# Weighted sums two batches behind in the cross attention of a four-layer Perceiver, and no identity matmuls in layer 0's feed-forward

### What is the reference?

```python
# layer 2: cross attention with a bias per head, query and key
q, k, v = proj(layernorm(x), Wq), proj(ctx, Wk), proj(ctx, Wv)
att = softmax(q @ k.T / sqrt(8) + fside)        # (32, 16, 32, 257)
out = (att @ v) @ Wo
# layer 3: the same without the bias per key, with biases in the projections
scores = (q @ k.T) / sqrt(8); attn = softmax(scores); ctx = attn @ v; out = ctx @ Wo.T + bo
# layer 0, feed-forward: one shared expert and 8 routed ones, the top 2 gates of each token
h = silu(x @ W1[e]) * (x @ W3[e]); y += weight[e] * (h @ W2[e])
```

### What was edited?

In both cross attentions the weighted sums and the tail of batch k-2, in place of k-1, are done in step k, so a second buffer for the turned probabilities comes in. The queries are spread over 8 head slots in place of 16, and each pair of groups reads the same slots, so the spread tensor has 256 columns in place of 512. GpSimd spreads the next queries ahead of the tail. Several waits of ScalarE and VectorE on their own last instruction are gone; the dependences that need them are waited for elsewhere. In layer 0's feed-forward the five identity matmuls are gone, the activation table is prepared ahead, and VectorE makes the first hidden product ahead of the expert weights.

```diff
@@ -246,12 +246,13 @@
...
-        x_qb = [ar(1024 + 512 * q, 512) for q in range(2)]
+        x_qb = [ar(1024 + 256 * q, 256) for q in range(2)]
+        x_m8 = ar(1536, 8)
...
         x_s = [ar(6156 + 1028 * q, 1028).rearrange("p (g k) -> p g k", g=HG) for q in range(2)]
-        x_pt = ar(8212, 1024).rearrange("p (c n) -> p c n", c=2)
+        x_pt = [ar(a, 1024).rearrange("p (c n) -> p c n", c=2) for a in (8212, 10240)]
@@ -764,7 +765,7 @@
...
-            ff("l0f", XNT, lambda: keep_clock(5, 5), second=True)
+            ff("l0f", XNT, second=True)
@@ -1171,7 +1172,7 @@
...
-                    m = pe.matmul(PS[:, x_bank(g), 0:KEYS], x_qb[q][r, P * g:P * g + P],
+                    m = pe.matmul(PS[:, x_bank(g), 0:KEYS], x_qb[q][r, P * (g % 2):P * (g % 2) + P],
@@ -1204,7 +1205,7 @@
...
-                                          x_pt[:, c, x_at(g):x_at(g) + P], start=(c == 0), stop=(c == 1),
+                                          x_pt[q][:, c, x_at(g):x_at(g) + P], start=(c == 0), stop=(c == 1),
@@ -1224,8 +1225,8 @@
...
-                        if not start:
-                            x_pv((k - 1) % 4, first and k == 1)
+                        if not (first and k < 2):
+                            x_pv((k - 2) % 4, first and k == 2)
@@ -1253,8 +1254,8 @@
...
-                    if b:
-                        x_pv((b - 1) % 4, b == 1, b == LIVE, kv_v(b - 1) if b > LIVE else None)
+                    if b > 1:
+                        x_pv((b - 2) % 4, b == 2, b == LIVE + 1, kv_v(b - 2) if b > LIVE + 1 else None)
@@ -1263,6 +1264,7 @@
...
+                    x_pv(2)
@@ -1271,6 +1273,7 @@
...
+                    x_pv(2, values=kv_v(B - 2))
@@ -1591,6 +1594,7 @@
...
+            prepare(LAYERS_FF["l0f"][1])
@@ -1765,16 +1769,16 @@
                 def x_keys(k):
...
-                    act.wait_ge(sig["xk_taken"], seen.up("xk_taken"))
...
-                def x_turned(first=False):
+                    seen.up("xk_taken")
...
+                def x_turned(q, first=False):
...
-                    act.copy(x_pt[:, :, 0:256], PS[:, 6, :].rearrange("p (c n) -> p c n", c=2))\
+                    act.copy(x_pt[q][:, :, 0:256], PS[:, 6, :].rearrange("p (c n) -> p c n", c=2))\
...
-                    act.wait_ge(sig["xpt_a"], seen.up("xpt_a"))
+                    seen.up("xpt_a")
@@ -1783,19 +1787,22 @@
...
-                    act.wait_ge(sig["xexp"], seen.up("xexp"))
+                    seen.up("xexp")
...
                 def x_four(first=False, last=False):
...
                         if not (first and k == 0):
-                            x_turned(first and k == 1)
+                            x_turned((k - 1) % 2, first and k < 3)
...
+                        if not (first and k < 2):
+                            act.wait_ge(sig["xsum_spread"], seen.up("xsum_spread", 2))
...
                 def x_stored():
                     for k in range(4):
-                        x_turned()
+                        x_turned((k - 1) % 2)
+                        act.wait_ge(sig["xsum_spread"], seen.up("xsum_spread", 2))
@@ -1804,14 +1811,15 @@
...
-                    seen.loop((B - LIVE) // 4, {"xexp": 16, "xmax": 8, "xpt_ready": 8, "xpt_a": 4, "xu_ready": 4},
+                    seen.loop((B - LIVE) // 4, {"xexp": 16, "xmax": 8, "xpt_ready": 8, "xsum_spread": 8, "xpt_a": 4, "xu_ready": 4},
...
-                    seen.loop(B // 4 - 2, {"xexp": 16, "xmax": 8, "xpt_ready": 8} |
+                    seen.loop(B // 4 - 2, {"xexp": 16, "xmax": 8, "xpt_ready": 8, "xsum_spread": 8} |
...
-                x_turned()
-                seen.up("xu_ready")
+                x_turned(1)
+                seen.up("xu_ready", 2)
+                seen.up("xsum_spread", 4)
@@ -2063,6 +2071,7 @@
...
                     hidden(0)
+                    middle()
                     unit(8)
@@ -2245,13 +2254,15 @@
...
-            share(8, g_e)
-            dve.tensor_scalar(f_w[:, :, 0:8], f_w[:, :, 0:8], 1.0 / 3.0, None, ALU.mult).then_inc(sig["dve_ran"], 1)
-            dve.wait_ge(sig["dve_ran"], seen.up("dve_ran"))
-            dve.memset(f_w[:, :, 8:9], 1.0 / 3.0).then_inc(sig["dve_ran"], 1)
-            dve.wait_ge(sig["dve_ran"], seen.up("dve_ran"))
-            dve.wait_ge(sig["x_half_a"], 2)
-            ff("l0f", into=X)
...
+            def weights():
+                share(8, g_e)
+                dve.tensor_scalar(f_w[:, :, 0:8], f_w[:, :, 0:8], 1.0 / 3.0, None, ALU.mult).then_inc(sig["dve_ran"], 1)
+                dve.wait_ge(sig["dve_ran"], seen.up("dve_ran"))
+                dve.memset(f_w[:, :, 8:9], 1.0 / 3.0).then_inc(sig["dve_ran"], 1)
+                dve.wait_ge(sig["dve_ran"], seen.up("dve_ran"))
+                dve.wait_ge(sig["x_half_a"], 2)
+            ff("l0f", into=X, middle=weights)
@@ -2472,7 +2483,7 @@
...
-                        dve.memset(SM[:, 502:503], 0.0)
+                        dve.memset(SM[:, 502 + pair:503 + pair], 0.0)
@@ -2485,19 +2496,18 @@
...
-                    dve.wait_ge(sig["xmax"], seen.up("xmax", 0))
...
-                def x_turned():
...
+                def x_turned(q):
...
-                    dve.tensor_copy(x_pt[:, :, 256:512], PS[:, 7, :].rearrange("p (c n) -> p c n", c=2))\
+                    dve.tensor_copy(x_pt[q][:, :, 256:512], PS[:, 7, :].rearrange("p (c n) -> p c n", c=2))\
...
-                    dve.wait_ge(sig["xpt_d"], seen.up("xpt_d"))
+                    seen.up("xpt_d")
...
                 def x_values(k):
...
-                    dve.wait_ge(sig["xv_taken"], seen.up("xv_taken"))
+                    seen.up("xv_taken")
@@ -2508,22 +2518,24 @@
...
-                    dve.wait_ge(sig["xt_ready"], seen.up("xt_ready", 2))
+                    dve.wait_ge(sig["xt_ready"], seen.up("xt_ready"))
...
-                    dve.wait_ge(sig["xt_ready"], seen.up("xt_ready"))
+                    seen.up("xt_ready", 2)
...
                 def x_four(c, first=False, last=False):
...
                         if not (first and k == 0):
-                            x_turned()
+                            x_turned((k - 1) % 2)
...
-                        if not (first and k == 0):
-                            x_tail(c * 4 + (k - 1), (k - 1) % 2, first and k < 3)
+                        if first and k < 2:
+                            dve.wait_ge(sig["xmax"], seen.up("xmax", 0))
+                        else:
+                            x_tail(c * 4 + (k - 2), k % 2, first)
@@ -2544,13 +2556,14 @@
                     def x_stored(c):
...
-                            x_turned()
+                            x_turned((k - 1) % 2)
...
-                            x_tail(c * 4 + (k - 1), (k - 1) % 2)
+                            x_tail(c * 4 + (k - 2), k % 2)
...
-                x_turned()
+                x_turned(1)
+                x_tail(B - 2, 0)
@@ -2857,13 +2870,16 @@
             def spread(extra):
...
-                m16 = w("mask16").unsqueeze(2).broadcast_to([P, H, 32])
+                m16 = w("mask16")
+                pool.tensor_tensor(x_m8, m16[:, 0:8], m16[:, 8:16], ALU.add).then_inc(sig["pool_ran"], 1)
+                pool.wait_ge(sig["pool_ran"], seen.up("pool_ran"))
+                m8 = x_m8.unsqueeze(2).broadcast_to([P, 8, 32])
...
                 def x_queries(b, q, first):
...
-                    qv = x_q[:, bass.ds(b * 32, 32)].unsqueeze(1).broadcast_to([P, H, 32])
-                    pool.tensor_tensor(x_qb[q].rearrange("p (h q) -> p h q", h=H), qv, m16, ALU.mult)\
+                    qv = x_q[:, bass.ds(b * 32, 32)].unsqueeze(1).broadcast_to([P, 8, 32])
+                    pool.tensor_tensor(x_qb[q].rearrange("p (h q) -> p h q", h=8), qv, m8, ALU.mult)\
@@ -2896,20 +2912,21 @@
...
                 def step(b, q, more=True):
-                    x_tail(b - 1, 1 - q, q)
                     if more:
                         x_queries(b + 2, q, False)
+                    x_tail(b - 2, q, q)
...
-                x_sums(0, 0)
-                x_sums(0, 1)
-                x_queries(2, 0, False)
-                step(1, 1)
+                for q in range(2):
+                    x_queries(2 + q, q, False)
+                    x_sums(q, 0)
+                    x_sums(q, 1)
...
+                x_tail(B - 2, 0)
```

### Where does the old version spend its time?

One profiled execution on the slowest core, in us unless ns is written; L12 is line 12 of the kernel. 1 busy time (PEld: TensorE's weight loads), 2 busy tenths in 40 slices (PEclk: granted clock), 3 DMA queues, 4 the chain that ended last, 5 costly groups with the idle time before them and its releaser, 6 DMA issues.

```text
span 1232.4 us, 27234 instructions
## 1 busy us (share of the span) xinstructions
PE 1110.5 (90%) x9283; PEld 764.3 (62%) x9283; DVE 698.6 (57%) x2035; ACT 601.7 (49%) x1278; POOL 379.8 (31%) x552
## 2 busy tenths in 40 slices
PE   7879998999998899999988569899999998988788
PEld 4455666788876566666655356577777775655454
DVE  5674445555554755777874566534243435877673
ACT  5542224343442654777764132444343435777665
POOL 2207002112111205555531150222222312666460
PEclk9979999999999989999999769799999999999979
DMA  8600120222221003455530401011111121100000
GB/s 263 238 1 26 39 69 23 54 55 54 54 54 37 2 1 112 135 147 148 150 131 1 73 3 44 14 51 52 52 52 51 53 59 31 40 1 2 1 3 18
DMA packets 64860, 73.76 MB, mean 60 GB/s; under 512 B 5936, under 2 KB 57408, under 8 KB 64392
## 3 DMA queue, kind: packets, MB, share of 16 engines
q1 hardware_dynamic: 61496, 64.14, 18.9%
q0 software_dynamic: 1376, 7.49, 1.9%
q10 hardware_dynamic: 1904, 0.98, 0.5%
HBM read 69.98 MB, written 0.52 MB: 57 GB/s over the span
## 4 chain that ended last, share of the span: by engine, by line
PE 61%; POOL 11%; issue 11%; DVE 7%; ACT 6%; DMA 2%; POOLq 1%; ACTq 1%; SPq 0%; DVEq 0%
PE PS L543 13%; PE PS L555 12%; POOL AR L2866 5%; PE PS L830 5%; PE PS L794 4%; PE PS L546 3%; PE PS L837 2%; PE PS L781 2%; ACT AR L1416 2%; ACT XN L1416 1%; DMA AR<-AR 1%; PE PS L949 1%; PE PS L924 1%; PE PS L820 1%; POOL OT L2894 1%
## 5 line engine op out<-in xcount | busy, mean ns | idle before, releaser
L555 PEld LDWEIGHTS PS<-WB,AR 128*128 128x128 f32 x1504 | 182.3, 193 | 43.0 <-issue 37.8
L555 PE MATMUL PS<-WB,AR 128*128 128x128 f32 x1504 | 182.7, 276 | 0.5 <-DVE X L2039 0.5
L1416 ACT ACTIVATE AR<-PS,WB 128x512 f32<-128x512 f32 x160 | 110.0, 687 | 148.6 <-PE PS L543 139.8
L2039 DVE SCALAR_TENSOR_TENSOR ACC<-PS,SM,ACC 128x128 f32<-128x128 f32 x192 | 54.1, 344 | 96.1 <-PE PS L555 95.1
L1914 DVE TENSOR_TENSOR AR<-PS,AR 128x512 f32<-128x512 f32 (+2 forms) x71 | 49.8, 701 | 96.1 <-ACT AR L1416 40.7
L543 PE MATMUL PS<-ZT,WB 128*128 128x512 f32 x208 | 99.5, 601 | 0.5 <-ACT AR L1416 0.3
L1174 PE MATMUL PS<-AR 64*128 64x257 f32 x512 | 90.7, 429 | 9.9 <-POOL AR L2866 9.7
L1416 ACT ACTIVATE AR<-PS 128x512 f32<-128x512 f32 (+2 forms) x83 | 43.7, 526 | 89.9 <-PE PS L546 71.8
L543 PE MATMUL PS<-XNT,WB 128*128 128x512 f32 x168 | 87.5, 628 | 0.0
L2811 POOL TENSOR_TENSOR AR<-AR,SM 128x516 f32<-128x516 f32 x32 | 33.7, 1054 | 155.6 <-ACT SM L1416 93.8
L1185 PE MATMUL PS<-W,AR 128*128 128x128 f32 x512 | 76.5, 280 | 1.4 <-ACT AR L1416 1.4
(11 more groups left out here) (339 smaller groups left out, 2162.4 us busy)
## 6 DMA issues: line engine op xcount, KB each, us to landing
WB<-in_units SPq DMA_DIRECT2D x49, 385.0 KB, 3.1
CTX<-in_fside SPq DMA_DIRECT2D x32, 514.0 KB, 4.0
CTX<-in_ctxT SPq DMA_DIRECT2D x72, 130.0 KB, 2.1
CTX<-in_ctxN SPq DMA_DIRECT2D x32, 129.0 KB, 2.3
CTX<-in_ctxN SPq DMA_DIRECT2D x4, 516.0 KB, 5.5
AR<-in_ctxN SPq DMA_DIRECT2D x4, 516.0 KB, 9.7
AR<-in_ctxN SPq DMA_DIRECT2D x32, 64.5 KB, 3.0
AR<-in_l1x_w POOLq DMA_DIRECT2D x1, 2048.0 KB, 8.1
```

The source lines that it names most:

```text
L555: m = pe.matmul(PS[:, 4 + hh, 128 * t:128 * t + 128], f_h[hh][:, c, 128 * t:128 * t + 128], WB[:, q, 2 * UNIT + 128 * c:2 * UNIT + 128 * c ...
L1416: return act.activation(o, i, fn, **k)
L2039: ins = dve.scalar_tensor_tensor(out=a, in0=y, scalar=f_w[:, 4 * hh + t, bass.ds(e, 1)], in1=a, op0=ALU.mult, op1=ALU.add)
```

### How fast was the old version?

| | |
|---|---|
| time, median of 3 runs | 1232.21 us (1228.77 to 1236.35) |
| the profiled execution: time, span | 1234.18 us, 1232.4 us |
| mean granted TensorE clock | 0.961 of full speed |
| busy share PE, DVE, ACT, POOL | 90%, 57%, 49%, 31% |
| busiest lines in the chain that ended last | PE L543 13%, PE L555 12%, POOL L2866 5% |

### What happened to the run time?

Change in run time: -2.7%.

The changed kernel took 1196.68 us (median of 4, 1196.42 to 1206.08), the kernel before 1232.9 us (median of 4 as well); the ratio is 0.9726, 95% interval 0.967 to 0.9782. The profiled execution took 1196.92 us and spans 1195.0 us.

What follows compares the result with a forecast made beforehand. No engine was taken as full in the cross attentions: four hand one batch round and TensorE waits at fixed places. 1232.2 - 11 (layer 2) - 14 (layer 3) - 1 (layer 0) + 2 (fill, drain) = 1208 us, range 1194 to 1223.

Steps and rivals of the forecast that it cites:

- Layer 2, forecast 11 us: Layer 2 cross attention: sums two batches behind remove TensorE's wait for VectorE's copy; 0.35 us a batch, 32 times.
- VectorE would be next: Layer 2 cross attention: VectorE, 70 to 80% busy with short gaps, limits the gain, so not the whole 0.7 us returns.
- 0.33 us ahead of the weights for the values: Layer 2 cross attention: TensorE's idle time each step for ScalarE's copy of the keys, 0.33 us, claimed to stay.
- Layer 3, forecast 14 us: Layer 3 cross attention: queries put first and halved open GpSimd's loop; 0.45 us a batch over 32 batches.
- The loop through GpSimd's tail and the queries: Layer 3: the 1.05 us query spread queues behind GpSimd's tail, then VectorE's tail, then the sums, over two batches.
- The mis-sized term: Layer 3 cross attention: 0.45 us taken back of about 1.0 us idle, over 32 batches, 14 us.
- The fear that ScalarE's exponentials would hold the pace: Layer 3 cross attention: once the loop opens, ScalarE's exponentials and VectorE's maxima set the pace; no separate size given.
- Layer 0, forecast 1 us: Layer 0: five identity matmuls go, but fill a wait for the gates; first hidden product comes earlier; 1 us gained.
- Longer fill and drain: Both cross-attention pipelines: one more tail each gives back about 2 us in all.
- The way to the other side: Lower TensorE clock in layer 0, some 6 us, attentions at the old step, 2 us more drain: 1240 us; little chance.

### Why the time fell into the forecast range while the cause was another

The kernel was forecast at 1208 us in a range of 1194 to 1223 and took 1196.68 us. It fell by 36 us where 24 were forecast. The main cause of the measured outcome is the removal of ScalarE's and VectorE's waits on their own last instruction: with them put back the kernel took 1224.27 us, so that 8.5 of the 36 us were left, and with nothing but them taken out of the kernel before it took 1214.98 us, 17 of the 36 us. The forecast named these waits only as a reason why less would come back. Between the two profiled executions 37.4 us went, 13.4 more than forecast: 3.7 in layer 3, 3.0 in layer 0, 2 of a loss that did not show, and 4.5 at the end of the program, where nothing was changed.

- **Layer 2, forecast 11 us from the weighted sums two batches behind; measured 11.1 us.** That the size fits is luck, for the step that gives it failed. The idle time of TensorE ahead of the sums (0.38 and 0.27 us), with the name of VectorE's copy on it, was read as a wait that a longer lag removes. With the own waits alone out, at the old lag, the stretch fell from 143.5 to 132.5 us; with the lag alone undone it stayed at 133.6 us; with the own waits put back it took 143.8 us, lag and queries in place. By its trace the copy came late because VectorE was late, and VectorE was late because of its own waits. In 120 us of the stretch before it waited (total us, times, longest):

```profile
DVE SM L2475 <- DVE AR L2512: 8.1, 25, 0.7
DVE SM L2475 <- DVE AR L2492: 3.7, 24, 0.2
DVE AR L2512 <- DVE AR L2510: 2.8, 17, 0.2
DVE AR L2492 <- PE PS L1185: 0.8, 2, 0.4
```

  The first is behind its tail, the second behind its copy, the third inside the tail, and only the last, 0.8 us, is for another engine. That VectorE would be next was forecast; that it already set the step was not. Putting back ScalarE's share alone left 133.3 us, so ScalarE's waits by themselves are not the cause. That VectorE's by themselves are is argued from its trace; the run with them alone was not made.

  The profile of before points elsewhere: followed back through the same 120 us, its chain runs through GpSimd's spread of the queries (22.8%), more of GpSimd, and time with no releaser (48.4%). That loop did not set the step either: with the queries wide and late but the own waits out the stretch took 132.5 us, and with the queries halved and early but the own waits in, 143.8.

  The bound now is TensorE, as far as the runs show: the stretch took 132.4 to 132.5 us with all parts in, with the queries alone undone and with the own waits alone out. Its busy time by itself would not show it, since it read 139.8 of 143.8 us for the same matmuls with the own waits put back.

  The forecast also took 0.33 us ahead of the weights for the values as idle time of TensorE that stays, a wait for ScalarE's copy of the keys. It is idle time of the weight loads alone: in the kernel before, the scores ahead of it ran to 547.04 us by the profile and these matmuls started at 546.98. It did stay, now with "issue" as its name, and cost nothing.
- **Layer 3, forecast 14 us; measured 17.7 us.** The loop through GpSimd's tail and the queries was there, but it was one of three. Taken one after another: own waits out, 128.4 to 122.3 us; narrower queries ahead of the tail too, 117.2 us; the lag of two as well, 110.7 us. That is 6.1, 5.1 and 6.5 us. In the other direction the waits weigh more: putting them back costs 11.8 us, 6.9 of them ScalarE's. Parts that open one loop each are worth most together. Whether the narrower queries or their earlier place did it was not tried apart.

  The mis-sized term is 0.45 us of about 1.0 us idle in each of 32 steps; its parts were off to both sides. The 1.0 us is 0.65 ahead of the sums and 0.35 for the queries, but the wait for the queries came 19 times, not 32, and the two waits were 12.8 and 5.7 us in the stretch, some 0.6 us a step. The first steps had nothing to give, as they took 4.05 us in both kernels. In the 24 full steps behind them 3.84 us on average became 3.14, so 0.7 us came back.

  The fear that ScalarE's exponentials would hold the pace was not empty: the 256 matmuls of the turn read 40.1 us busy, 36.3 before and 36.2 with the lag alone undone, and in 100 us of the changed kernel their weights waited 5.2 us for exponentials:

```profile
PEld PS L1186 <- ACT AR L1419: 5.2, 25, 0.8
```

  So some 4 us of the 109.2 that TensorE reads as busy here are waiting (an estimate, 40.1 less 36.2).
- **Layer 0, forecast 1 us; measured 4.0 us.** The forecast said that the identity matmuls only fill a wait for the gates, so that they cost little. They did not only fill. The timeline of before, and then of after, shows it:

```profile
93.18 4.46 PE L498 MATMUL PS<-W 128*128 128x512 f32 x10
...
94.00 1.42 DVE L1914 TENSOR_TENSOR AR<-PS,AR 128x512 f32<-128x512 f32 x2
...
97.47 1.02 PE L543 MATMUL PS<-XNT,WB 128*128 128x512 f32 x2
```

```profile
92.20 0.69 DVE L1922 TENSOR_TENSOR AR<-PS,AR 128x512 f32<-128x512 f32 x1
...
92.95 1.13 PE L544 MATMUL PS<-XNT,WB 128*128 128x512 f32 x2
```

  The products are the two 128 x 512 ones of VectorE, which stood behind the expert weights and end at 95.42; TensorE's next half begins at 97.47, 2.1 us later, when the identity matmuls are through. After the change it begins at 92.95, behind the first of them. Counted from the start of the stretch that is 11.27 us before and 7.25 us after, the whole 4.0 us. With layer 0 put back alone the kernel took 1201.51 us, and that stretch 109.2 us, in part by a lower clock. The identity matmuls, the earlier table load and the order of the products were not tried apart.
- **Longer fill and drain, forecast 2 us lost.** It is inside the two stretches and was not measured by itself; their sum, 28.8 us won against 25 less 2, shows that it did not decide.
- **The end of the program, not in the forecast, 4.5 us.** No instruction of it was changed. It ran at a mean granted clock of 0.87 of 2.4 GHz before and 0.93 after. The windows from the four identity matmuls to the second group of the values, before and then after (PEclk is the last but two):

```profile
1185.70:1197.90 12.20, 12.20 (x208) 8.19 (x208) 7.55 (x12) 5.79 (x10) 12.04 (x6) 0.50 0.01 2
```

```profile
1152.60:1161.10 8.50, 8.46 (x208) 5.21 (x208) 5.49 (x9) 4.75 (x9) 8.36 (x7) 0.80 0.02 5
```

  Before, TensorE had stood idle for 2.16 us and then ran 12.2 us at 1.2 GHz; after the change it idled as long and the same work took 8.5 us, as the low level was shorter. With only the lag undone the end took 62.0 us, with the own waits put back 65.9 us, with the own waits alone out of the kernel before 63.0 us. What decides it was not isolated, so these 4.5 us are luck as far as the forecast goes.
- **The way to the other side**, a lower clock in layer 0 and attentions that stay as they were, did not come: the clock in layer 0's first windows was 0.74 and 0.88, against 0.88 and 0.75 before, and it was 1.00 from there to 110 us.

The Trainium skill, "VectorE: DVE Perf Modes", section "The DRAIN you can't avoid", says of chained copies that the semaphore costs nothing extra (13.88 us for eight of them either way). This case's trace differs for waits on the engine's own last instruction: 0.15 to 0.22 us of idle time at most of them, and 11 us in layer 2 when they and ScalarE's were taken out. Here the measurement decides. The same section warns that the next instruction can read a result of the one before it stale without a semaphore. This kernel keeps the wait there (VectorE's tail still waits for its masked product ahead of the last step), and took out waits that the engine's next instruction does not need; no run here leaves out one that is needed.

### What carries over to other kernels?

A consumer's wait names who came last, not why it was late: ask whether that engine itself had idle time that another engine ended. If nearly all its idle time is behind its own instructions, it may set the pace at 79% busy, as here, and the cheapest gain is to drop the waits whose result its next instruction does not read, before anything is restructured. Several loops of nearly the same length hide each other, so price each part with the others already in place. And a TensorE that reads as busy may be held up all the same: count what the same matmuls take in both kernels.

### What did the runs show of the hardware?

A wait on its own last instruction left VectorE idle for 0.15 us behind a copy of 128 x 512 and for 0.22 us behind a step of 128 x 32. From start to start it cost 0.17 and 0.29 us (0.85 against 0.68, 0.47 against 0.18), as the next instruction otherwise starts before the last has ended. On ScalarE it cost about 0.14 us (exponentials 0.60 us apart with the wait, 0.46 us without). A held-up TensorE reads as busy: the matmuls of layer 2 took 139.8 us of busy time with VectorE's and ScalarE's waits put back and 130.8 without. Runs of one kernel differ by 10 us along with TensorE's granted clock: the changed kernel took 1196.4 us at a mean of 0.966 and 1206.08 us at 0.956. Differences of a few microseconds are therefore read from a stretch at the same clock, and not from the total.
